# Four fills of the expert lists issued from ScalarE's queue instead of GpSimd's, and fewer register loads on TensorE in the unrolled slots

## The chip, the cores and the metric

The kernel runs on one core of a Trainium2 chip. The metric is the device time of one execution in microseconds (us); of several runs the median is given. The engines are called PE (TensorE), DVE (VectorE), ACT (ScalarE), POOL (GpSimd) and SP (SyncE). Each has its own instruction queue, and they wait for each other by semaphores. SP, ACT and POOL can issue transfers (DMAs).

## What is computed

A block of two layers over 8 sequences of 256 tokens with 256 features, in float32: chunked linear attention with per-head decay and a gate, then a mixture of 8 experts in which each token goes to one.

```python
x = x + attention(layernorm(x), log_decay, Wq, Wk, Wv, Wo, Wg1, Wg2, norm_w)   # 16 heads, chunks of 128
h = layernorm(x)
route = sigmoid(h @ router_w)                  # 8 experts
best, prob = argmax(route), max(route)
y = 0
for e in range(8):
    t = silu(h @ gate_w[e]) * (h @ up_w[e])    # 256 -> 512
    y = y + where(best == e, t @ down_w[e], 0) # 512 -> 256
out = x + y * prob
```

## The kernel before

**Stages.** A "pair" is one sequence, two tiles of 128 tokens; NP = 8. The attention runs pair by pair as a software pipeline written out by hand. At the end of each pair the tokens are written to `sorted_rows` in DRAM, a table with a list of rows for each expert, by indirect DMAs from POOL (`sort`, L472). A row is 267 words: the features, the mean, the root, the probability and the token's number.

**Slots.** The expert part works on 23 slots of 128 rows, each taken from one expert's list. Lists end in the middle of a slot, so behind the last token of each list 128 rows are filled with `pad_row` (zeros and a token number past the end, so that the store leaves them out). These are the eight fills: SP writes those of the even lists (`fill_ends` in SP's block, L332 to L337), POOL those of the odd ones (`fill_ends` in POOL's block, L358 to L364). Each fill loads the row number from `fill_row` into a register of the issuing engine and issues a DMA of 128 rows.

The first 5 slots (EARLY) are known from a table made after 6 pairs (`early_table`); the others from `late_table` (L1047 to L1061), which also writes `fill_row` (L1048). Slots 0 to 5 are unrolled and run on plain float32 weights; 6 to 22 run in a loop that splits the weights in two parts (`split`).

**One slot** passes these steps, each a small function that is called in a hand-written order in each engine's block. Increments of a semaphore count slots, so "xs1 has reached 3" says that x1_out of slots 0, 1 and 2 is done:

- SP `load_xs`: loads the slot's rows into `xs` (two buffers, called vx in the trace), L330. It waits until the steps that used the buffer two slots ago are done: up_ps, xsT_ps, few, xs1, and in the unrolled slots sg and hh. For slot 5 it also waits for the late table and for all fills: `filled` (SP's own), `filled_too` (the other four).
- PE `xs_turn` (L1485) transposes; ACT `xsT_out` (L651) copies the result out of PSUM.
- PE `gate2` (L1500) and `up2` (L1513): the two products, 4 matmul passes each of 512 columns. ACT `h_silu` (L672) is the silu of the first; DVE `hidden` (L1093) multiplies.
- ACT `x1_out` (L677) makes the residual; DVE `keep_few` (L1067, L1068) saves the probability and token number, after the store two slots ago has landed.
- PE `h_turn` (L1521), ACT `hT_out` (L682), PE `down` (L1536), DVE `combine` (L1100), POOL `store` (L478), an indirect DMA.

Weights of all experts lie in `w_exp`; which expert a slot has is in `slot_w`. `weights_of` (L252 to L256) waits for the table and loads the offset into a register of the engine. In the unrolled slots PE calls it in gate2, in up2 and in down, each for itself; in the loop `down_weights` calls it once ahead of the step.

Around the change the order on ACT is: hT_out(1), h_silu(2), x1_out(2), xsT_out(3), hT_out(2), h_silu(3). On POOL: sort of pair 6, store(0), sort of pair 7, fill_ends, store(1), store(2). On SP: load_xs of slots 0 to 4, fill_ends, load_xs(5), load_xs(6). On PE: gate2(2), counts, h_turn(1), up2(2), xs_turn(3), down(1), gate2(3), h_turn(2), up2(3), xs_turn(4), down(2), gate2(4), h_turn(3), up2(4), xs_turn(5), down(3), gate2(5).

Of the kernel before, what the change touches and what calls it, by code (L numbers as in the profile page):

```python
# [14 lines left out]
P = 128  # L15
# [19 lines left out]
def lightning_block(nc, x, log_decay, wq, wk, wv, wo, wg1, wg2, norm_w, router_w, gate_w, up_w, down_w, out):  # L35
# [3 lines left out]
    E, _, F = gate_w.shape  # L39
    T = B * N // P  # L40
    NP = B
    KC = D // P
# [4 lines left out]
    ROOM = B * N + P  # L47
# [14 lines left out]
    sorted_rows = nc.dram_tensor("sorted_rows", (ROWS, ROW), F32, kind="Internal").ap()  # L62

    with ExitStack() as ctx:
        def sb(name, shape, dt=F32):
            return ctx.enter_context(nc.sbuf_tensor(name, shape, dt))
# [6 lines left out]
        def sem(name):  # L73
            if name not in sems:
                sems[name] = ctx.enter_context(nc.semaphore(name))
            return sems[name]


        w_exp = sb("w_exp", [P, E * EW])
# [35 lines left out]
        pad_row = sb("pad_row", [P, ROW])  # L115
# [74 lines left out]
        fill_row = sb("fill_row", [1, E], I32)  # L190
# [6 lines left out]
        xsT = [q2[:], kd[:].rearrange("p (c t) -> p c t", c=KC)]  # L197
# [12 lines left out]
        SB = [S[:, 512 * j:512 * j + 512] for j in range(4)]  # L210
# [9 lines left out]
        def reached(eng, name, n):  # L220

            if n > 0:
                eng.wait_ge(sem(name), n)

        def settle(eng):
            eng.sem_inc(sem("waited"), 1)
# [21 lines left out]
        def split(s):  # L248

            return not s.known() or s.index() >= SPLIT  # L250

        def weights_of(eng, value_load, s):  # L252
            if s.known():
                eng.wait_ge(sem("slot_w"), 1 if s.index() < EARLY else 2)
                settle(eng)
            return value_load(slot_w[0:1, bass.ds(s.index(), 1)], min_val=0, max_val=(E - 1) * EW)  # L256
# [3 lines left out]
        def slot(n):  # L260
            return Slot(n // 2, n % 2)
# [85 lines left out]
        def _(pool):  # L347
# [7 lines left out]
            pool.wait_ge(sem("dist"), 1)  # L355
            nc.gpsimd.tensor_scalar(dist[:], dist[:], 0.0, None, ALU.max).then_inc(sem("dist"), 1)

            def fill_ends():  # L358
                pool.wait_ge(sem("fill_row"), 1)
                pool.wait_ge(sem("pad"), 2)  # L360
                for e in range(1, E, 2):
                    r = nc.gpsimd.value_load(fill_row[0:1, e:e + 1], min_val=0, max_val=E * ROOM - P)
                    settle(pool)
                    pool.dma_start(sorted_rows[bass.ds(r, P), :], pad_row[:, :]).then_inc(sem("filled_too"), 16)  # L364

            def heads_constants():
                nc.gpsimd.memset(same_head[:], 1.0).then_inc(sem("sh"), 1)
                blocks = same_head[:].rearrange("p (h d) -> p h d", d=HD)
                pool.wait_ge(sem("sh"), 1)
                nc.gpsimd.affine_select(out=blocks, in_=blocks, compare_op=ALU.is_ge, fill=0.0, base=0,  # L370
                                        pattern=[[-HD, HPC], [0, HD]], channel_multiplier=1).then_inc(sem("sh"), 1)
                pool.wait_ge(sem("sh"), 2)
                nc.gpsimd.affine_select(out=blocks, in_=blocks, compare_op=ALU.is_ge, fill=0.0, base=HD - 1,
                                        pattern=[[HD, HPC], [0, HD]], channel_multiplier=-1).then_inc(sem("sh"), 1)
# [131 lines left out]
            sort(NP - 2)  # L506
            store(slot(0))
            sort(NP - 1)
            fill_ends()
            store(slot(1))  # L510
            store(slot(2))
            store(slot(3))
# [9 lines left out]
        def _(act):  # L522
# [130 lines left out]
            held = {}  # L653
# [13 lines left out]
            def h_silu(s):  # L667
                ready(act, "gate2_ps", s)
                if s.known() and s.index() == 0:
                    reached(act, "pv", 4 * NP)  # L670
                freed(act, "hh", s)
                nc.scalar.activation(sg[s.half], SB[0], ACT.Silu, scale=xs[s.half][:, ROOT:ROOT + 1]).then_inc(sem("sg"), 1)  # L672

            def x1_out(s):
                landed(act, "xs_in", s)
                freed(act, "yo", s)
                nc.scalar.activation(x1[s.half], xs[s.half][:, 0:D], ACT.Identity, bias=xs[s.half][:, MEAN:MEAN + 1]).then_inc(sem("xs1"), 1)  # L677
# [58 lines left out]
            xsT_out(slot(2))  # L736
            hT_out(slot(1))
            h_silu(slot(2))
            x1_out(slot(2))
            xsT_out(slot(3))  # L740
            hT_out(slot(2))
# [493 lines left out]
        def _(pe):  # L1235
# [241 lines left out]
            def xs_turn(s):  # L1477
# [7 lines left out]
                    ins = nc.tensor.transpose(SB[3][:, c * P:(c + 1) * P], xs[s.half][:, c * P:(c + 1) * P], ident[:])  # L1485
                ins.then_inc(sem("xsT_ps"), 1)

            def gate2(s):
                w = None if split(s) else weights_of(pe, nc.tensor.value_load, s)
                ready(pe, "xsT", s)  # L1490
                if s.known() and s.index() == 0:
                    pe.wait_ge(sem("w_exp"), 16 * 3 * E)
                freed(pe, "sg", s, back=1)
                if split(s):
                    ready(pe, "g_high", s, extra=-SPLIT)
                    split_passes(SB[0], s, lambda c: slice(c * F, (c + 1) * F),
                                 lambda: ready(pe, "g_low", s, extra=-SPLIT)).then_inc(sem("gate2_ps"), 1)
                    return
                for c in range(KC):
                    ins = nc.tensor.matmul(SB[0], xsT[s.half][:, c, :], w_exp[:, bass.ds(w + c * F, F)],  # L1500
                                           start=(c == 0), stop=(c == KC - 1))
                ins.then_inc(sem("gate2_ps"), 1)

            def up2(s):
                w = None if split(s) else weights_of(pe, nc.tensor.value_load, s)
                freed(pe, "hh", s, back=1)
                if split(s):
                    ready(pe, "u_high", s, extra=-SPLIT)
                    split_passes(SB[1], s, lambda c: slice((KC + c) * F, (KC + c + 1) * F),
                                 lambda: ready(pe, "u_low", s, extra=-SPLIT)).then_inc(sem("up_ps"), 1)  # L1510
                    return
                for c in range(KC):
                    ins = nc.tensor.matmul(SB[1], xsT[s.half][:, c, :], w_exp[:, bass.ds(w + (KC + c) * F, F)],  # L1513
                                           start=(c == 0), stop=(c == KC - 1))
                ins.then_inc(sem("up_ps"), 1)

# [4 lines left out]
                    ins = nc.tensor.transpose(SB[2][:, c * P:(c + 1) * P], hh[s.half][:, c * P:(c + 1) * P], ident[:])  # L1521
                ins.then_inc(sem("hT_ps"), 1)

            held = {}

            def down_weights(s):
                held["w"] = weights_of(pe, nc.tensor.value_load, s)

            def down(s):
                w = held.pop("w") if "w" in held else weights_of(pe, nc.tensor.value_load, s)  # L1530
                ready(pe, "hT", s)
                freed(pe, "yo", s, back=1)
                if s.known() and s.index() == 0:
                    reached(pe, "og", NP)
                for c in range(FC):
                    ins = nc.tensor.matmul(OT[:, 0:D], hT[s.half][:, c, :], w_exp[:, bass.ds(w + GU + c * D, D)],  # L1536
                                           start=(c == 0), stop=(c == FC - 1))
                ins.then_inc(sem("down_ps"), 1)
# [130 lines left out]
```

## Time and profile before

| what | value |
|---|---|
| median of 3 runs | 283.31 us (283.02 to 283.65) |
| profiled execution: its time, its span | 284.46 us, 282.8 us |
| PE busy | 263.0 us (93% of the span) |
| DVE, ACT, POOL busy | 198.6, 143.9, 79.9 us |
| mean granted clock of TensorE | 0.986 |
| chain that ended last, by engine | PE 77%, DVE 7%, issue 7%, DMA 2%, ACT 2%, SP's queue 2% |

The span runs from the first to the last instruction of the profiled execution; its time is 1.7 us more. Matmuls are pipelined and their ends are modelled, so the busy time of PE says little by itself. "PEld" is the weight load of PE, "PEq", "SPq", "ACTq" the engines' sequencers, which work on registers, waits and DMA issues. "issue" is time in which an engine waited for nothing that the profile shows. The chain is followed backwards from the last instruction to what released each step.

### The profile page before, as it was taken

What the parts mean: (1) busy time and instruction counts of PE and PEld (TensorE: products, weight loads), DVE (VectorE), ACT (ScalarE), POOL (GpSimd) and SP (SyncE); (2) the same over time, 40 slices, a digit from 0 to 9 for tenths busy, and PEclk for the clock granted to TensorE, in tenths of its full rate; (3) what the DMA queues carried; (4) which work ended last, traced back from release to release, by engine and by line L of the source; (5) the groups of instructions that cost most, each with busy time, mean ns of one, the idle gap of its engine ahead of it and who ended that gap; (6) DMA issues with size and microseconds to landing.
All of it is one profiled execution on the core that took longest, in us unless ns stands there. A gap on an engine that the chain in (4) does not pass through costs nothing.

```text
span 282.8 us, 6878 instructions
## 1 busy us (share of the span) xinstructions
PE 263.0 (93%) x2048; PEld 209.0 (74%) x2049; DVE 198.6 (70%) x513; ACT 143.9 (51%) x304; POOL 79.9 (28%) x157
## 2 busy tenths in 40 slices
PE   5999999999999999997988997999999999999980
PEld 5897979787887978785635554588788788788860
DVE  7958487978888797869655612478868868868820
ACT  2654627355353537250234222577677577577530
POOL 5083113250606152413013721131131131121121
PEclk9999999999999999998999999999999999999996
DMA  7723304426181752341101341011111111121100
GB/s 203 249 76 118 129 3 127 134 104 198 46 257 39 263 165 100 131 133 42 42 0 40 135 157 57 20 61 52 29 58 39 28 54 35 42 65 40 35 0 0
DMA packets 18715, 24.78 MB, mean 88 GB/s; under 512 B 2769, under 2 KB 13410, under 8 KB 18690
## 3 DMA queue, kind: packets, MB, share of 16 engines
q1 hardware_dynamic: 15456, 19.18, 21.5%
q0 software_dynamic: 2112, 4.99, 4.9%
q10 hardware_dynamic: 1122, 0.30, 0.5%
q8 instruction: 14, 0.23, 0.3%
q14 instruction: 11, 0.09, 0.1%
HBM read 18.93 MB, written 6.45 MB: 90 GB/s over the span
## 4 chain that ended last, share of the span: by engine, by line
PE 77%; DVE 7%; issue 7%; DMA 2%; ACT 2%; SPq 2%; POOL 1%; DVEq 0%; ACTq 0%; POOLq 0%
PE OT L1536 12%; PE S L1241 8%; PE S L1337 6%; PE S L1468 6%; PE S L1471 6%; PE S L1474 6%; PE AO L1398 5%; PE OT L1362 4%; PE XT L1241 4%; PE S L1521 3%; DVE probs L880 3%; PE XT L1376 3%; PE AO L1414 2%; PE S L1500 2%; PE S L1290 2%
## 5 line engine op out<-in xcount | busy, mean ns | idle before, releaser
L478 POOL DMA_INDIRECT out<-kT,tok_u x23 | 24.9, 1085 | 90.0 <-DVE kT L1100 89.4
L1536 PE MATMUL OT<-w_exp,qb 128*128 x184 | 44.1, 382 | 1.3 <-ACT qb L682 0.8
L880 DVE TENSOR_TENSOR probs<-S,decay 128x1024 f32<-128x1024 f32 x32 | 37.8, 1218 | 4.6 <-PE S L1337 4.4
L1536 PEld LDWEIGHTS OT<-w_exp,qb 128*128 128x128 f32 x184 | 33.2, 190 | 6.1 <-issue 2.3
L1081 DVE TENSOR_TENSOR w_lo<-w_exp,w_hi 128x1024 fp32r<-128x1024 f32 x17 | 20.8, 1225 | 22.1 <-ACT w_hi L661 22.1
L661 ACT ACTIVATE w_hi<-w_exp 128x1024 fp32r x17 | 18.0, 1059 | 25.1 <-PE S L1474 25.1
L1468 PE MATMUL S<-w_hi,xT 128*128 128x512 f32 x68 | 25.5, 455 | 0.0
L682 ACT ACTIVATE qb<-S 128x512 f32<-128x512 f32 x23 | 13.5, 586 | 22.4 <-PE S L1521 22.4
L1093 DVE SCALAR_TENSOR_TENSOR probs<-S,vx,probs 128x512 f32<-128x512 f32 x23 | 17.1, 744 | 8.2 <-PE S L1513 6.6
L1471 PE MATMUL S<-w_hi,xT_low 128*128 128x512 f32 x68 | 21.4, 396 | 0.5 <-DVE xT_low L1073 0.5
L1362 PE MATMUL OT<-probs,vx 128*32 128x128 f32 x512 | 21.1, 288 | 0.4
L1474 PE MATMUL S<-w_lo,xT 128*128 128x512 f32 x68 | 21.4, 395 | 0.0
L1086 DVE TENSOR_TENSOR w_lo<-w_exp,w_hi 128x1024 fp32r<-128x1024 f32 x17 | 20.7, 1215 | 0.0
L551 ACT ACTIVATE qb<-XT,parity 128x512 f32<-128x512 f32 x16 | 10.1, 684 | 19.5 <-PE XT L1241 19.5
L1337 PE MATMUL S<-qb,kT 32*128 32x256 f32 x256 | 18.3, 399 | 1.8 <-DVE probs L880 1.8
L447 POOL TENSOR_TENSOR qd<-q,q_decay 128x256 f32<-128x256 f32 x8 | 5.9, 733 | 47.0 <-ACT q L552 47.0
L472 POOL DMA_INDIRECT sorted_rows<-pay,pos x16 | 16.4, 1024 | 8.8 <-issue 8.5
L665 ACT ACTIVATE w_hi<-w_exp 128x1024 fp32r x17 | 17.9, 1055 | 0.0
L1362 PEld LDWEIGHTS OT<-probs,vx 128*32 128x32 f32 x512 | 12.8, 113 | 6.6 <-DVE probs L880 2.7
L1398 PE MATMUL AO<-w_o,onT 128*128 128x265 f32 x64 | 16.0, 389 | 0.0
L672 ACT ACTIVATE probs<-S,vx 128x512 f32<-128x512 f32 x23 | 15.7, 682 | 0.6 <-PE S L1500 0.6
L1100 DVE SCALAR_TENSOR_TENSOR kT<-OT,few,xn 128x256 f32<-128x256 f32 x23 | 11.1, 483 | 6.6 <-PE OT L1536 6.0
(245 smaller groups left out, 580.3 us busy)
## 6 DMA issues: line engine op xcount, KB each, us to landing
w_exp<-in_L_ffn_gate_w SPq DMA_DIRECT2D x8, 512.0 KB, 3.6
w_exp<-in_L_ffn_up_w SPq DMA_DIRECT2D x8, 512.0 KB, 5.2
w_exp<-in_L_ffn_down_w SPq DMA_DIRECT2D x8, 512.0 KB, 6.5
vx<-sorted_rows SPq DMA_DIRECT2D x23, 134.0 KB, 2.1
xin<-in_L_attn_x SPq DMA_DIRECT2D x8, 256.0 KB, 2.7
sorted_rows<-pad_row POOLq DMA_DIRECT2D x5, 134.0 KB, 2.4
sorted_rows<-pad_row SPq DMA_DIRECT2D x4, 134.0 KB, 2.7
out<-kT,tok_u POOLq DMA_INDIRECT x23, 2.5
```

The source lines that it names most:

```text
L478: pool.indirect_dma_start(out=out_rows, out_offset=bass.IndirectOffsetOnAxis(ap=tok_u[s.half][:, 0:1], axis=0), in_=yo[s.half], in_offset= ...
L880: nc.vector.tensor_tensor(probs[t][:, c, :, :].rearrange("p (j a) s -> p j (a s)", a=2), S[:, :].rearrange("p (j x) -> p j x", j=4)[:, :, ...
L1081: nc.vector.tensor_tensor(wx_lo[:, 0:KC * F], w_exp[:, bass.ds(held["w"], KC * F)], wx_hi[:, 0:KC * F].bitcast(F32), ALU.subtract).then_in ...
L1086: nc.vector.tensor_tensor(wx_lo[:, KC * F:GU], w_exp[:, bass.ds(held["w"] + KC * F, KC * F)], wx_hi[:, KC * F:GU].bitcast(F32), ALU.subtra ...
L1241: ins = nc.tensor.matmul(dst, lhs, rhs, start=(i == 0), stop=(i == len(pairs) - 1))
L1337: ins = nc.tensor.matmul(SB[j][:, c * 2 * P:(c + 1) * 2 * P], kT[p % 2][r, c, t * P:(t + 1) * P], qb[p % 2][r, :, c, t * P:(t + 1) * P], s ...
L1362: ins = nc.tensor.matmul(OT[32 * j:32 * j + 32, cols], vx[p % 2][:, t, c * QS + j, a, :], probs[t][:, c, 2 * j + a, :], start=(a == 0 and ...
L1398: ins = nc.tensor.matmul(o[:, 0:AW], onT[:, c, t * P:(t + 1) * P], w_o[:, c, :], start=(c == 0), stop=(c == KC - 1))
L1468: nc.tensor.matmul(dst, xs_hi[s.half][:, c, :], wx_hi[:, cols(c)], start=(c == 0), stop=False)
L1471: nc.tensor.matmul(dst, xs_lo[s.half][:, c, :], wx_hi[:, cols(c)], start=False, stop=False)
L1474: ins = nc.tensor.matmul(dst, xs_hi[s.half][:, c, :], wx_lo[:, cols(c)], start=False, stop=(c == KC - 1))
L1536: ins = nc.tensor.matmul(OT[:, 0:D], hT[s.half][:, c, :], w_exp[:, bass.ds(w + GU + c * D, D)], start=(c == 0), stop=(c == FC - 1))
```

## The change

The POOL function `fill_ends` with its call is removed. A function of the same name is added in ACT's block and called behind h_silu(2), ahead of x1_out(2). It issues the same four fills. On PE the register that gate2 has loaded for an unrolled slot is kept in a dictionary `held` and used by up2 and down of that slot. In the loop and behind it the register loads are what they were.

```diff
@@ gpsimd
-            def fill_ends():
-                pool.wait_ge(sem("fill_row"), 1)
-                pool.wait_ge(sem("pad"), 2)
-                for e in range(1, E, 2):
-                    r = nc.gpsimd.value_load(fill_row[0:1, e:e + 1], min_val=0, max_val=E * ROOM - P)
-                    settle(pool)
-                    pool.dma_start(sorted_rows[bass.ds(r, P), :], pad_row[:, :]).then_inc(sem("filled_too"), 16)
...
             sort(NP - 1)
-            fill_ends()
             store(slot(1))
@@ scalar
+            def fill_ends():
+                act.wait_ge(sem("pad"), 2)
+                act.wait_ge(sem("fill_row"), 1)
+                for e in range(1, E, 2):
+                    r = nc.scalar.value_load(fill_row[0:1, e:e + 1], min_val=0, max_val=E * ROOM - P)
+                    act.dma_start(sorted_rows[bass.ds(r, P), :], pad_row[:, :]).then_inc(sem("filled_too"), 16)
...
             hT_out(slot(1))
             h_silu(slot(2))
+            fill_ends()
             x1_out(slot(2))
@@ tensor
+            held = {}
+
             def gate2(s):
-                w = None if split(s) else weights_of(pe, nc.tensor.value_load, s)
+                if s.known() and not split(s):
+                    held[s.index()] = weights_of(pe, nc.tensor.value_load, s)
...
-                    ins = nc.tensor.matmul(SB[0], xsT[s.half][:, c, :], w_exp[:, bass.ds(w + c * F, F)],
+                    ins = nc.tensor.matmul(SB[0], xsT[s.half][:, c, :], w_exp[:, bass.ds(held[s.index()] + c * F, F)],
...
             def up2(s):
-                w = None if split(s) else weights_of(pe, nc.tensor.value_load, s)
...
-                    ins = nc.tensor.matmul(SB[1], xsT[s.half][:, c, :], w_exp[:, bass.ds(w + (KC + c) * F, F)],
+                    ins = nc.tensor.matmul(SB[1], xsT[s.half][:, c, :], w_exp[:, bass.ds(held[s.index()] + (KC + c) * F, F)],
...
-            held = {}
-
             def down_weights(s):
-                held["w"] = weights_of(pe, nc.tensor.value_load, s)
+                if not s.known() or s.index() not in held:
+                    held["next"] = weights_of(pe, nc.tensor.value_load, s)
 
             def down(s):
-                w = held.pop("w") if "w" in held else weights_of(pe, nc.tensor.value_load, s)
+                w = held[s.index()] if s.known() and s.index() in held else held["next"]
```

## Rows read from the trace of the kernel before

**Rows 1.** What PE waited for, whole span: us in total, times, longest.
```profile
PE S L1500 <- issue: 1.1, 2, 0.7
...
PE OT L1536 <- issue: 0.6, 1, 0.6
```

**Rows 2.** Timeline of PE, 150 to 182 us: start, us, line, tiles.
```profile
161.85 1.88 PE L1500 MATMUL S<-w_exp,kd 128*128 x4
...
170.00 1.88 PE L1513 MATMUL S<-w_exp,q 128*128 x4
```

**Rows 3.** Chain of work that ended last, 158 to 183 us: start, us, what.
```profile
157.99 0.16 DVE fill_row L1048
...
161.97 0.07 DVE tok_u L1068
...
162.32 0.35 SPq L330
...
162.78 0.28 SPq L336
...
163.51 0.36 SPq L337
...
166.91 2.90 DMA sorted_rows<-pad_row
...
170.79 2.23 DMA vx<-sorted_rows
...
173.50 0.56 issue
...
178.48 0.47 ACTq L256
```

**Rows 4.** Line L364, POOL's fills: ns min/median/max, first and last start.
```profile
L364 POOL DMA_DIRECT2D sorted_rows<-pad_row x4: 539/554/610, 160.2 to 163.4; - x4
...
DMA to landing us min/median/max: 2.1/2.3/2.6
```

**Rows 5.** Timeline of POOL and DVE, 158 to 185 us.
```profile
164.24 1.02 POOL L478 DMA_INDIRECT out<-kT,tok_u  x1 [0.33 <-issue]
...
169.14 0.17 DVE L1067 COPY few<-vx 128x2 f32<-128x2 f32 x1 [2.46 <-DMA out<-kT,tok_u]
```

**Rows 6.** Lines L336 and L337, SP's fills: load, issue, landing.
```profile
L336 SPq TENSOR_LOAD <-fill_row x4: 270/276/357, 162.8 to 166.1; - x4
...
L337 SPq DMA_DIRECT2D sorted_rows<-pad_row x4: 332/338/363, 163.5 to 166.9; - x4
...
DMA to landing us min/median/max: 2.1/2.7/2.9
```

**Rows 7.** Timeline of the start, 0 to 16 us: DMA issues.
```profile
0.89 0.54 ACTq L523 DMA_DIRECT2D ld_one<-in_L_attn_log_decay  x1
...
1.92 0.46 SPq L294 DMA_DIRECT2D w_exp<-in_L_attn_Wk  x1
...
2.46 0.45 ACTq L526 DMA_DIRECT2D w_exp<-in_L_attn_Wo  x1
```

**Rows 8.** Timeline of ACT, 140 to 185 us.
```profile
158.39 0.60 ACT L682 ACTIVATE qb<-S 128x512 f32<-128x512 f32 x1 [3.95 <-PE S L1521]
...
159.45 0.51 ACT L677 ACTIVATE xn<-vx 128x256 f32<-128x256 f32 x1
...
178.24 0.60 ACT L682 ACTIVATE qb<-S 128x512 f32<-128x512 f32 x1 [4.32 <-PE S L1521]
```

**Rows 9.** PE's timeline, then windows: busy of PE, PEld, DVE, ACT, POOL; clock; DMA.
```profile
130.56 1.15 PE L1337 MATMUL S<-qb,kT 32*128 32x256 f32 x16 [1.76 <-DVE probs L880]
...
130.00:135.00 5.00, 4.44 (x58) 3.43 (x59) 4.83 (x15) 0.63 (x1) 1.67 (x4) 0.67 0.15 55
...
132.00:133.00 1.00, 1.00 (x28) 0.95 (x24) 0.97 (x5) 0.00 (x0) 0.18 (x1) 0.50 0.37 137
...
172.00:174.00 2.00, 0.44 (x2) 0.20 (x2) 0.90 (x3) 0.38 (x1) 0.00 (x0) 1.00 0.33 119
```

## The prediction

> **What bounds the kernel now.** I read the page first, for the chain of work that ended last: PE holds by far most of it (the table above), and idle time of other engines costs nothing by itself. Then I looked for the places where PE is not what is waited for, and which of them the diff touches. The whole diff acts between 138 and 180 us, where the attention part ends and the first six slots of the expert part (0 to 5, unrolled) run. In the list of what PE waited for, all the PE idle time that a register load can explain is in two lines: 1.1 us before L1500 in two places, and 0.6 us before L1536 in one [rows 1]. The other large idle time of PE in this stretch is the 1.18 us from the end of up2(4), 170.00 + 1.88 = 171.88, to 173.06 [rows 2], when xs_turn(5) transposes what the load of slot 5 has brought.
>
> Next I followed the chain through that stretch in order of time [rows 3]. The reader is to see that from 162 to 173 us it holds no PE work at all: it runs on SP's queue. keep_few(2) ends at 162.04 on DVE, SP issues the load of slot 4 at 162.32, then its own four fills from 163.51 to 166.91, waits 2.90 us until the last has landed, issues the load of slot 5 at 170.79, which takes 2.23 us, and at 173.06 PE turns it. At 173.50 comes 0.56 us of "issue" and, at 174.06, down(3). So the stretch is bounded by a queue of transfers on SP. The four fills that the change moves are not in the chain: GpSimd issued its last at 163.4 and they land within 2.6 us [rows 4], by 166.0, while SP's last one lands at 169.8. The load of slot 5 waits for both sets, and SP's is the late one.
>
> **Part 1, the fills leave GpSimd.** Behind them GpSimd issues store(1), at 164.24 [rows 5]; it can now go earlier, by at most the time the fills take. keep_few(3) on DVE waits for that store, and it ran at 169.14 [rows 5]. SP needs keep_few(3) for the load of slot 5, but needed the fills of 169.8 longer. So this gain reaches nobody: zero. If SP's fills landed early, the value of store(1) would be at most the 0.7 us between the two.
>
> **Part 2, the fills arrive on ScalarE.** Each is a register load, some register operations and a DMA issue. On SP one load takes 276 ns and the issue 338 [rows 6], and with the gaps between them one fill follows another every 1.13 us (3.40 us from the first issue to the fourth [rows 3]). For ScalarE the trace has the load of another table, 0.47 us at 178.48 where the engine had been without one [rows 3], and I take SP's 0.28 for the three that follow the first. Of DMA issues on ScalarE it has some only at the start of the kernel: 0.54 and 0.45 us, where SP beside it needed 0.46 [rows 7]. So ScalarE's issue lies between SP's for the same transfer (0.34) and its own longest (0.54). I take SP's plus 0.03, since side by side the mean of ScalarE's two is that far above SP's.
>
> When do they start? The sequencer works ahead of the engine: with hT_out(4) started at 178.24 [rows 8], it was loading a register for the step behind h_silu(5) at 178.48, 0.24 later [rows 3]. The same places in slot 2: hT_out(1) starts at 158.39, so the first load starts at 158.63. fill_row was written at 158.15 [rows 3], so there is no wait for it. From load to issue SP needs 0.73 (162.78 to 163.51 [rows 3]); with a first load of 0.47 instead of 0.28 that is 0.92, so first issue 159.55, fourth 3.40 later at 162.95, done with 0.36 + 4 x 0.03 at 163.4.
>
> What is queued behind? x1_out(2), then xsT_out(3), of which the first ran at 159.45 [rows 8] and the second once PE had turned slot 3. x1_out(2) now starts near 163.5 and ends near 164.0; xsT_out(3) ends near 164.3. Two engines wait for these:
> - SP. load_xs(4) waits for xs1 to reach 3, and the third increment is x1_out(2). Until now this was met at 159.96, long before keep_few(2). Now it is the last condition, met at 164.0. With 0.28 from condition to issue, as from 162.04 to 162.32, the load of slot 4 is issued at 164.28 instead of 162.32: 1.96 us later. All of SP's fills stand behind it and shift alike.
> - PE. gate2(3) waits for xsT(3) and ran at 161.85 [rows 2]. It now starts near 164.4, 2.55 later, and the PE work after it up to the end of up2(4), 171.88, is done at 174.43.
>
> The last of SP's fills took 2.90 us to land where the median is 2.7 and the least 2.1 [rows 6]. It then shared the engines with store(1) and with fills close behind GpSimd's; both are now earlier, so I take the median, a gain of 0.20. The load of slot 5 lands 1.96 - 0.20 = 1.76 later, at 174.8. PE is there at 174.43 and waits 0.35: the SP queue stays the bound, with PE close behind.
>
> **Part 3, registers loaded once.** Eleven loads go: up2 of slots 0 to 5 and down of slots 0 to 4 now use the register of gate2. The load in gate2 stays, and both of the idle times before L1500 belong to gate2 (slots 1 and 2), so nothing of the 1.1 us is won. The up2 loads, and those of down in slots 0, 1, 2 and 4, lie under matmuls. down(3) follows a stall, with an empty PE queue, and the 0.56 us of "issue" before it is its load [rows 1, 3]. All of it goes, if a stall still stands there, as I expect: -0.56. The least is 0, if the stall vanishes.
>
> **Sum**, at the start of down(3): +1.96 - 0.20 - 0.56 = +1.20 us. Behind that point chain and work are what they were (gate2(5) loads its register under down(3)), so the shift reaches the end. The profiled execution had a span of 282.8 and 284.46 in all, which is 1.15 above the median of the runs, 283.31. Added to the profiled execution the sum gives a span of 284.0 and 285.7; to the median, **284.5 us**.
>
> Bounds of this case. Upper: each issue on ScalarE 0.54 instead of 0.37 gives 4 x 0.17 = 0.7, so +1.9. Lower: a first load of 0.28 and a landing of 2.1 bring SP's load early, but then PE is the bound: its arrival at 174.43 - 0.19 = 174.24 is 1.18 past 173.06, less 0.56 gives +0.6. So 283.9 to 285.2.
>
> **Two rules of the Trainium skill.** A register load took SP 276 ns [rows 6]. The page "DMA: Bandwidth & Descriptors", section "Latency and other measured facts", gives a floor of about 600 ns for such a load. By that the four loads would add 0.3 us each and the time would be near 285.7; the trace has 0.28 on SP and 0.47 on ScalarE, so it disagrees and the trace decides. A fill from GpSimd landed 2.3 us after its issue, one from SP 2.7 [rows 4, 6]. The same page of the Trainium skill, section "Issuing engines are not separate DMA queues", says that all issuers share the same 16 DMA engines and that using several only saves issue time. By that rule the move can win at most GpSimd's issue time, which part 1 prices at zero. Another section of that page of the Trainium skill ("Issuing engine by pattern") calls transfers issued from SP or ScalarE generally faster than GpSimd's; these landings do not bear that out, and landing earlier would win nothing here.
>
> **Rivals.**
> - *The clock falls.* PE now idles some 2.4 us before gate2(3) (162.0 to 164.4). In this trace PE stood still for 1.76 us up to 130.56, and soon after, from 132 to 133, the granted clock was 0.50, the 1.2 GHz level; 1.7 us of idle time in two parts around 173 left it at 1.00 [rows 9]. An idle time of 2.4 is longer than both. From 130 to 135 the mean was 0.67, so the fall took 0.33 x 5 = 1.65 us of full clock. PE would then reach xs_turn(5) at 174.43 + 1.65 = 176.1, be the bound, and the sum is 3.0 - 0.56 = +2.5: 285.8. Against it: a fall does not follow each idle, and the work around this one is dense.
> - *ScalarE's DMA issue is much dearer*, for instance because it waits until h_silu(2), which is busy up to x1_out(2)'s start of 159.45 [rows 8], is done. That puts all 0.7 to 1 us later, +2.0 to +2.2 and 285.4.
> - *The costs cancel.* If a fill takes ScalarE some 0.8 to 0.9 us, SP's load of slot 4 comes 0.6 to 0.9 late, and landing and saved load make good most of it: about 283.3. Nothing of the kind stands in the rows.
> - *Faster.* The move is free if x1_out(2) ends before keep_few(2), at 162.04. Its engine time is 0.5, so four fills have 158.63 to 161.5, 0.73 each: just the 1.13 of SP without the issue itself. Below that period the -0.56 of down(3) and the -0.20 stand alone and the time is 282.6. It needs a DMA issue that costs ScalarE's sequencer nothing, and the least shown is 0.45 [rows 7].
> - That the change doesn't do what it says can be left out: the wait on xs1 and the order on ScalarE are in the code.
>
> **Chances.** Forecast 0.50; clock 0.30; dear issue 0.07; cancel 0.08; faster 0.05. A measurement of this kernel can tell about 0.2%, 0.57 us, from no change; both ends of the first three cases are above it. Slower 0.87, same 0.08, faster 0.05. The range leaves out the last two cases and the top of the clock's: 283.9 to 285.9.
>
> **What would show it.** In the profile after: four fills on ScalarE's queue from 159.5 to 163.4; x1_out(2) near 163.5; SP's load of slot 4 near 164.3, now released by an activation of L677's kind; an idle time of PE of over 2 us before L1500 near 162 to 164, released by xsT_out; PE still waiting for the load of slot 5, near 174.8, for less than 1.2 us; no "issue" before L1536 of slot 3; and a granted clock of 1.00 from 160 to 180. The prediction is wrong if ScalarE's fills follow each other in under 0.9 us, if the load of slot 4 still goes out near 162.3, or if the clock falls.

## The result, and the profile after

The changed kernel took 285.41 us (median of 5 runs, 284.91 to 285.44), the kernel before 283.31 (median of 5, 282.83 to 283.65): a ratio of 1.0065, interval 1.0046 to 1.0083. The change costs 2.1 us of the median. The forecast was 284.5 in a range of 283.9 to 285.9, slower with a chance of 0.87. So the sign was right and the time lay in the range, but it lay near the price of a rival, the falling clock (285.8), and not at the likeliest case.

The profiled execution took 285.41 us in all, its own median, with a span of 283.7 and a mean granted clock of 0.983. That of before was 1.15 above its median. 0.56 of this had been lost already ahead of the stretch at issue: hT_out(1) starts at 157.83 in after, and at 158.39 in before [rows 8]. The two executions already differ by as much at 130 us, ahead of anything that the change touches. I therefore read each later time of after as that time plus 0.56 when I hold it against the prediction.

The timeline of ScalarE in after (start, us, line, tiles; in brackets the idle time before and what ended it) shows the moved fills on ScalarE's queue and both steps behind them, where [rows 8] had x1_out(2) at 159.45:

```profile
157.83 0.60 ACT L680 ACTIVATE qb<-S 128x512 f32<-128x512 f32 x1 [4.00 <-PE S L1522]
158.32 0.68 ACT L663 ACTIVATE probs<-S,vx 128x512 f32<-128x512 f32 x1
158.87 3.68 ACTq L670 DMA_DIRECT2D sorted_rows<-pad_row  x4
162.66 0.51 ACT L675 ACTIVATE xn<-vx 128x256 f32<-128x256 f32 x1 [3.66 <-DVE kT L1099]
163.08 0.36 ACT L642 ACTIVATE kd<-S 128x256 f32<-128x256 f32 x1
```

The queries of L669 and L670 give the price of one fill on ScalarE (duration in ns as min/median/max, first and last start):

```profile
L669 ACTq TENSOR_LOAD <-fill_row x4: 287/337/475, 158.0 to 161.5; - x4
...
L670 ACTq DMA_DIRECT2D sorted_rows<-pad_row x4: 343/362/401, 158.9 to 162.2; - x4
```

x1_out(2) (L675) starts 0.1 after the last issue. The 3.66 us of idle time before it are put down to DVE by the profile; its real cause is the queue in front of it, which is in the lines above. The chain of work that ended last shows it too. The stretch that ran over SP's transfers in before [rows 3] now runs over ScalarE's loads and issues, and from there over PE alone:

```profile
157.98 0.47 ACTq L669
...
158.87 0.40 ACTq L670
...
160.00 0.38 ACTq L670
...
161.17 0.34 ACTq L670
...
162.21 0.34 ACTq L670
...
163.08 0.37 ACT kd L642
...
163.58 2.75 PE S L1502 x4
...
175.44 1.73 PE OT L1536 x8
```

PE's timeline in after, where the reader is to see the idle time before gate2(3) (L1502), and what the matmuls right behind it take:

```profile
163.58 2.75 PE L1502 MATMUL S<-w_exp,kd 128*128 x4 [2.12 <-ACT kd L642]
166.12 1.06 PE L1522 MATMUL S<-ident,probs 128*128 128x128 f32 x4
166.97 2.42 PE L1514 MATMUL S<-w_exp,kd 128*128 x4
...
171.18 1.88 PE L1502 MATMUL S<-w_exp,q 128*128 x4
...
175.06 0.38 PE L1484 MATMUL S<-ident,vx 128*128 128x128 f32 x2
175.27 1.89 PE L1536 MATMUL OT<-w_exp,qb 128*128 x8
```

gate2(3) takes 2.75 us, gate2(4) with the same matmuls 1.88. The windows of the same stretch (width, then busy time of PE, PEld, DVE, ACT and POOL, the granted clock, the DMA share and GB/s) give the reason:

```profile
162.00:164.00 2.00, 0.42 (x1) 0.30 (x2) 0.00 (x0) 0.78 (x2) 0.99 (x1) 1.00 0.41 141
164.00:165.00 1.00, 1.00 (x3) 0.41 (x2) 0.00 (x0) 0.00 (x0) 0.00 (x0) 0.82 0.50 141
165.00:168.00 3.00, 3.00 (x8) 1.58 (x7) 0.00 (x0) 0.79 (x2) 0.00 (x0) 0.50 0.45 154
168.00:169.00 1.00, 1.00 (x4) 0.47 (x3) 0.00 (x0) 0.78 (x2) 0.00 (x0) 0.97 0.29 103
```

After an idle time of 2.12 us PE resumed at the full clock, and within a microsecond the granted clock went to 0.50, the 1.2 GHz level, until 168. The loss is 0.18 + 3 x 0.50 + 0.03 = 1.7 us of PE at full clock.

SP's timeline in after gives the other limit: the load of slot 4 (first line) and SP's own fills.

```profile
163.56 0.34 SPq L330 DMA_DIRECT2D vx<-sorted_rows  x1
164.74 3.66 SPq L337 DMA_DIRECT2D sorted_rows<-pad_row  x4
172.63 0.36 SPq L330 DMA_DIRECT2D vx<-sorted_rows  x1
```

The last fill, issued at 168.06, took 3.6 us to land (median of the four 2.0), and the load of slot 5 went out at 172.63. With the median of such loads, 2.1, it is there near 174.7, and PE turned slot 5 at 175.06 without a wait. So in this execution the two bounds lie some 0.3 us apart: at the full clock PE would have been ready 1.7 us earlier, but would then have waited for slot 5 until 174.7. That is why this profile alone can't say what the clock cost.

### The profile page after: what moved, and what is told of

It is laid out like the page before. It is cut to its first block, busy times and chain, and to the rows that moved or that the text cites. A ratio compares the mean times of both kernels' runs of the same rounds, so it can differ in the third digit from the quotient of the medians.

```text
span 283.7 us, 6834 instructions
## 1 busy us (share of the span) xinstructions
PE 263.9 (93%) x2048; PEld 209.0 (74%) x2049; DVE 198.6 (70%) x513; ACT 143.8 (51%) x304; POOL 77.5 (27%) x153
## 4 chain that ended last, share of the span: by engine, by line
PE 81%; DVE 6%; issue 6%; ACT 2%; ACTq 1%; POOL 1%; DVEq 0%; POOLq 0%
PE OT L1536 12%; PE S L1240 8%; PE S L1336 6%; PE S L1467 6%; PE S L1470 6%; PE S L1473 6%; PE AO L1397 5%; PE OT L1361 4%; PE XT L1240 4%; PE S L1522 4%; PE S L1502 4%; DVE probs L879 3%; PE XT L1375 3%; PE AO L1413 2%; PE S L1289 2%
## 5 line engine op out<-in xcount | busy, mean ns | idle before, releaser
L1522 PEld LDWEIGHTS S<-ident,probs 128*128 128x128 f32 x92 | 11.8, 144 | 5.2 <-issue 2.7
```

## The experiments

Theory A, the prediction's first case: ScalarE's fills hold up x1_out(2), by it SP's load of slot 4, and SP's queue sets the end. Theory B, its clock rival: they hold up xsT_out(3), PE idles over 2 us, and the clock falls, so that PE sets the end. The expectations use other letters: their theory T has both delays and the clock, S has SP's delay alone (as A), P has PE's delay and the clock alone (as B), and D has the transfers themselves in SP's way; Q is the bound by SP's queue, R and G are on the registers. The kernel before, run beside them, took 283.46 us (23 runs), 283.18 (30 runs) and 283.58 (27 runs) in the three groups, which are E1 to E4, E5 to E8 and E9 to E12. The middle group ran on another chip than the other two, so across groups the ratios to the kernel before are the better measure. A ratio of 0.001 is 0.28 us.

### E1 and E2: each half of the change alone

E1 is the kernel before with the registers loaded once (the fills stay on GpSimd); E2 has the four fills on ScalarE and the old register loads. The diff of E1:

```diff
             def gate2(s):
-                w = None if split(s) else weights_of(pe, nc.tensor.value_load, s)
+                if s.known() and not split(s):
+                    held[s.index()] = weights_of(pe, nc.tensor.value_load, s)
...
             def up2(s):
-                w = None if split(s) else weights_of(pe, nc.tensor.value_load, s)
...
             def down(s):
-                w = held.pop("w") if "w" in held else weights_of(pe, nc.tensor.value_load, s)
+                w = held[s.index()] if s.known() and s.index() in held else held["next"]
```

and of E2, in ScalarE's program:

```diff
             h_silu(slot(2))
+            fill_ends()
             x1_out(slot(2))
```

> The registers are loaded once, the fills stay on GpSimd. Theory T (two delays on ScalarE's queue, one for SP, one for PE, and a clock that falls in PE's idle time): the 0.56 us of issue before down(3) goes and nothing else, so 282.7 us (ratio 0.998), PE idle before xs_turn(5) as before. Rival R (holding registers costs PE something): 283.3 or slower.

Measured: 283.42 us (282.99 to 285.54), ratio 0.9996, interval 0.9984 to 1.0007. A gain of 0.7 was expected; none is there. E1's profiled execution was its slowest run, 285.54. There the gap of 0.56 before down(3) [rows 3] is gone, as said. But the load of slot 5 left SP only at 171.02 (first line), PE waited 1.88 us for it where before had 1.18, and the clock fell behind that (granted 0.50 from 174 to 177):

```profile
171.02 1.84 SPq L330 DMA_DIRECT2D vx<-sorted_rows  x2
```

```profile
173.19 0.44 PE L1485 MATMUL S<-ident,vx 128*128 128x128 f32 x2 [1.88 <-DMA vx<-sorted_rows]
173.47 3.16 PE L1537 MATMUL OT<-w_exp,qb 128*128 x8
```

The eight matmuls of down(3) take 3.16 us where they otherwise take 1.9. So this one slow execution is explained, but not the median.

> The fills are on ScalarE as in the changed kernel, PE loads its registers as in the kernel before. Theory T: PE reaches xs_turn(5) after the load of slot 5 has landed, as in the changed kernel's profile, so the load before down(3) lies under matmuls and the time is that of the changed kernel within 0.3 us: 285.2 to 285.6 (ratio 1.007). Rival (a stall stands there and the saved load was worth 0.56 us in the changed kernel too): 285.9 or more (ratio 1.009).

Measured: 285.41 us (284.24 to 286.5), ratio 1.0074, interval 1.0053 to 1.0094. The move alone is the whole loss. E2's profiled execution was its fastest, 284.24, and has the same idle time with no fall behind it (the second line is the window behind it, as above; the last is down(3)):

```profile
163.44 1.98 PE L1499 MATMUL S<-w_exp,kd 128*128 x4 [2.12 <-ACT kd L642]
...
165.00:168.00 3.00, 3.00 (x13) 1.71 (x12) 0.39 (x1) 1.75 (x4) 0.00 (x0) 1.00 0.47 156
...
174.10 1.99 PE L1535 MATMUL OT<-w_exp,qb 128*128 x8 [0.49 <-issue]
```

So the same 2.12 us of idle time is followed by a fall in one execution and not in another. Without it E2 is at 284.24, 0.8 above before's median and near the forecast; its median is 1.2 higher. A part of the expectation failed: PE did not wait for slot 5 here, and yet a gap of 0.49 us stands before down(3), where the old register load was to lie under matmuls.

### E3, E4 and E5: the place in ScalarE's queue

The fills are moved back in ScalarE's program, all else as in after: behind x1_out(2) (E3), behind xsT_out(3) but ahead of x1_out(2) (E4), or behind both (E5). In this order:

```diff
-            fill_ends()
             x1_out(slot(2))
+            fill_ends()
             xsT_out(slot(3))
```

```diff
+            xsT_out(slot(3))
             fill_ends()
             x1_out(slot(2))
-            xsT_out(slot(3))
```

```diff
-            fill_ends()
             x1_out(slot(2))
             xsT_out(slot(3))
+            fill_ends()
```

> The changed kernel with x1_out(2) ahead of the four fills; xsT_out(3) stays behind them. SP's load of slot 4 goes out near 162.3 again, PE still idles about 2 us before gate2(3). Theory T: only the delay for PE is left, with the fall of the clock it sets the end alone: 284.9 to 285.3 (ratio 1.006); in an execution whose clock doesn't fall 283.9. Rival S (the delay of SP's load and fills is what costs, PE's idle time is hidden): 282.8 to 283.3 (ratio 0.999). Rival D (the transfers of ScalarE's queue hold up SP's fills, wherever x1_out stands): 285.4, as the changed kernel.

Measured: 284.2 us (283.28 to 284.82), ratio 1.0021, interval 1.0008 to 1.0035.

> The changed kernel with xsT_out(3) ahead of the four fills and x1_out(2) behind them. gate2(3) runs on time, but the fills start only when xsT_out(3) is under way, 1.7 us later, so x1_out(2) ends near 165.7 and SP's load of slot 4 goes out 3.7 us late, all of SP's fills and the load of slot 5 with it. Theory T: +3.7 less 0.56 for down(3), 286.4 (ratio 1.011), with a stall of PE of about 2 us before xs_turn(4) and one before xs_turn(5). Rival P (PE's idle time before gate2(3) and the clock are all of the cost): 282.8 to 283.3. Rival D: 285.4.

Measured: 286.44 us (285.98 to 286.85), ratio 1.0103, interval 1.0084 to 1.0123, as theory T had it.

> The changed kernel with the four fills behind xsT_out(3), so that neither x1_out(2) nor xsT_out(3) waits for them. They take ScalarE from about 160.4 to 165.0, where hT_out(2) is due at 164.2 and is needed at 166.0. Theory T (the cost of the change is its place in ScalarE's order): back to the kernel before, 283.3 to 283.5, since holding the registers alone measured 283.4; PE waits for the load of slot 5 as before. Rival D (ScalarE's transfers hold up SP's fills and the load of slot 5): 284.0 or more.

Measured: 283.27 us (281.67 to 285.83), ratio 1.0008, interval 0.9981 to 1.0035.

E5 has the same transfers from the same engine, a little later, and its median is back at the time of before, though its twelve runs spread more (two took 285.6 and 285.8). So the loss comes from the two steps behind the fills, not from the transfers. E3 and E4 then separate the two. E4's load of slot 4 went out only at 165.51, where after had it at 163.56, since x1_out(2) now stands behind xsT_out(3) and the fills; PE's timeline of E4 has two waits for transfers and none for ScalarE (the windows are those behind the two waits):

```profile
167.60 0.44 PE L1484 MATMUL S<-ident,vx 128*128 128x128 f32 x2 [2.25 <-DMA vx<-sorted_rows]
...
176.01 0.44 PE L1484 MATMUL S<-ident,vx 128*128 128x128 f32 x2 [2.34 <-DMA vx<-sorted_rows]
...
167.00:172.00 5.00, 4.40 (x19) 3.17 (x20) 0.64 (x4) 0.40 (x2) 0.80 (x1) 1.00 0.36 121
175.00:180.00 5.00, 3.99 (x17) 2.78 (x18) 0.48 (x1) 0.38 (x1) 0.40 (x1) 1.00 0.17 48
```

Both idle times are longer than the 2.12 us of after, and the granted clock stayed at 1.00 behind both.

In E3 the load of slot 4 is on time again (162.46), and PE's timeline shows only the other half:

```profile
163.95 1.98 PE L1502 MATMUL S<-w_exp,kd 128*128 x4 [1.80 <-ACT kd L642]
...
173.74 0.40 PE L1484 MATMUL S<-ident,vx 128*128 128x128 f32 x2
```

Here 1.80 us of idle time cost some 0.6 us against the kernel before. Against E5 it is 0.9 by the medians and 0.4 by the ratios, whose intervals overlap. It costs less than 1.80 because PE waited 1.18 us for slot 5 in before [rows 2], which takes up part of the delay. The profiled execution shows no fall after it. E3 fell between what the two theories expected of it.

### E6: the idle time of PE filled with matmuls

After, with eight matmuls of the identity on PE ahead of gate2(3) (16 in the trace), whose output nobody reads. The work on ScalarE and SP is untouched.

```diff
             down(slot(1))
+            keep_busy(8)
             gate2(slot(3))
```

> The changed kernel with 8 matmuls of 128x128 (about 1.7 us, into a bank nobody reads any more) on PE ahead of gate2(3), in its idle time. Theory T (the clock that falls after that idle time costs the changed kernel part of its time): the granted clock stays 1.00 from 162 to 170 and the load of slot 5 becomes the bound again, 284.5 to 284.9, 0.5 to 0.9 under the changed kernel's 285.4. Rival (the fall is hidden under the wait for the load of slot 5): 285.4 as before. If the added matmuls outlast the wait for xsT(3), later than 285.4.

Measured: 283.69 us (283.45 to 284.64), ratio 1.0023, interval 1.0009 to 1.0038, against 285.41 of after. PE's timeline:

```profile
161.81 1.95 PE L1418 MATMUL AO<-ident 128*128 128x128 f32 x16
164.09 1.98 PE L1507 MATMUL S<-w_exp,kd 128*128 x4 [0.33 <-ACT kd L642]
...
173.89 0.38 PE L1489 MATMUL S<-ident,vx 128*128 128x128 f32 x2
```

gate2(3) starts no earlier, useless work has been added, and the kernel is 1.7 us faster by the medians, 1.2 by the ratios (1.0065 and 1.0023, intervals apart). The windows of this profile show the full clock:

```profile
160.00:170.00 10.00, 9.67 (x49) 7.07 (x48) 3.21 (x13) 2.73 (x6) 1.09 (x2) 1.00 0.46 153
```

Under theory A this edit could have won nothing, since ScalarE and SP do what they did. So in the changed kernel the clock has a part in the loss, 1.2 to 1.7 of the 2.1 us. The mean granted clocks agree: in four of the five runs of after it was 0.983 to 0.985, in none of the 80 runs of the kernel before or the eleven of E6 below 0.986. The time is less than was expected (284.5 to 284.9), because I had taken SP's queue as a floor close below. In this profile SP waited 1.3 us behind its last issue for the fills, where it waited 3.1 in after, and PE turned slot 5 without a wait. E12 below repeats the edit with the old register loads and wins much less.

### E7 and E8: SP's fills ahead of the load of slot 4

In before SP waits, with its four fills queued behind, for keep_few(2) at 162. The other way to cut the stall is to issue them ahead of that load. The fills of the odd lists stay on GpSimd.

```diff
-            for n in range(EARLY):
+            for n in range(EARLY - 1):
                 load_xs(slot(n))
             fill_ends()
-            for n in range(EARLY, FIRST + 1):
+            for n in range(EARLY - 1, FIRST + 1):
```

E7 has registers loaded once, E8 the loads of before.

> The fills stay on GpSimd, the registers are loaded once, and SP issues its four fills ahead of the load of slot 4 instead of behind it. fill_row is ready at 158.15 and SP has nothing to do until 162.0, so the fills go out from 158.9 to 162.4, the load of slot 4 near 163.3 (1.0 us later, landing at 165.5, just ahead of xs_turn(4) at 165.7), and the load of slot 5 waits for keep_few(3) at 169.4 instead of the fills. Theory Q (the SP queue of load 4, four fills and load 5 bounds this stretch): PE's stall before xs_turn(5) of 1.2 us goes, 281.7 to 282.3 (ratio 0.995). Rival (slot 4's load comes too late, or keep_few(3) is as late as the fills): 283.2 to 283.6.

Measured: 282.9 us (282.69 to 283.52), ratio 0.9997, interval 0.9983 to 1.001. The gain that was expected of the shorter queue (281.7 to 282.3) is missed; no gain is measured.

> As e7_sp_fills_first, but PE loads its registers in gate2, up2 and down as in the kernel before. It tells what holding the registers is worth where the stall ahead of down(3) is short. Theory: 0.3 to 0.6 us more than e7_sp_fills_first, as the load before down(3) shows after even a short stall. Rival (the register loads are worth nothing, as the 283.4 of the registers alone suggests): equal to e7_sp_fills_first within 0.2 us.

Measured: 285.37 us (283.79 to 286.5), ratio 1.0086, interval 1.0052 to 1.0121.

The stall before slot 5 is gone in both, and the one that takes its place is before slot 4: the last fill delays that load to 163.96 (164.12 in E8). From PE's timelines, E7 first, then E8:

```profile
166.30 0.44 PE L1485 MATMUL S<-ident,vx 128*128 128x128 f32 x2 [0.70 <-DMA vx<-sorted_rows]
```

```profile
166.78 0.44 PE L1485 MATMUL S<-ident,vx 128*128 128x128 f32 x2 [1.11 <-DMA vx<-sorted_rows]
167.78 1.99 PE L1536 MATMUL OT<-w_exp,qb 128*128 x8 [0.56 <-issue]
```

The old loads cost 2.5 us here, of which the profile shows 0.56 as a gap. E8's six runs make two groups: three at 283.8 to 284.6 with a mean clock of 0.990 to 0.995, three at 286.1 to 286.5 with 0.982 or 0.983. In the second group the clock is lower by about 0.01, and 0.01 of 285 us is 2.9, so that could account for the distance between the groups, 2.2. It need not: E4's runs took 285.98 us at a mean clock of 0.982 and 286.44 at 0.992. That the clock falls because the gap follows right behind a stall is my reading, and no run isolates it. The only profile is of the first group; it also lacks a fall at 131 to 135 us, ahead of all of this, that eight of the fourteen profiles have and that costs 1.1 us (see the choice between SP's queue and PE's clock, below).

### E9 and E10: three fills ahead, one behind

As E7, but the fourth fill goes behind the load of slot 4, so that nothing holds that load up. E9 has registers loaded once, E10 the old loads.

```diff
-            fill_ends()
+            fill_ends((0, 2, 4))
+            load_xs(slot(EARLY - 1))
+            fill_ends((6,))
```

> The fills stay on GpSimd, the registers are loaded once, and SP issues three of its four fills ahead of the load of slot 4 (first 158.9, third done at 161.5) and one behind it. The load of slot 4 then goes out as in the kernel before, near 162.3, and the last fill at 163.5, landed by 167, so that neither xs_turn(4) nor xs_turn(5) waits. Theory Q (the SP queue bounds this stretch; part of it is luck of landing times, since e7 gained only 0.3 us at the median where the profile showed 1.4): 282.2 to 282.7, below e7's 282.9. Rival (the landing times of the fills don't matter at the median): 283.2 to 283.4.

Measured: 281.97 us (281.82 to 282.49), ratio 0.9945, interval 0.9925 to 0.9965: 1.6 us below the kernel before beside it, and below both kernels of the case. SP's timeline, and then PE's, with no stall left before slot 4 or slot 5:

```profile
159.18 2.70 SPq L337 DMA_DIRECT2D sorted_rows<-pad_row  x3
162.81 0.36 SPq L330 DMA_DIRECT2D vx<-sorted_rows  x1
164.08 0.33 SPq L337 DMA_DIRECT2D sorted_rows<-pad_row  x1
167.43 5.57 SPq L330 DMA_DIRECT2D vx<-sorted_rows  x2
```

```profile
165.47 0.38 PE L1487 MATMUL S<-ident,vx 128*128 128x128 f32 x2
...
171.29 0.38 PE L1487 MATMUL S<-ident,vx 128*128 128x128 f32 x2
```

The load of slot 5 leaves at 167.43 where before had 170.79 [rows 3].

> As e9_three_ahead, with the register loads of the kernel before. Theory G (a register load costs PE time only after a stall, where its queue has run dry): no stall is left, so equal to e9_three_ahead within 0.2 us. Rival (each load costs some time wherever it stands): 0.5 us or more above e9_three_ahead.

Measured: 283.59 us (282.79 to 284.94), ratio 1.0002, interval 0.9985 to 1.0019. This is a miss: the same time as E9 was expected, since E9 has no stall behind which a register load would show. E10's profile does have one. Its load of slot 4 left at 162.73, as early as E9's, and took 3.7 us until PE could turn it, where E9's was there by 165.47:

```profile
166.46 0.44 PE L1487 MATMUL S<-ident,vx 128*128 128x128 f32 x2 [0.88 <-DMA vx<-sorted_rows]
167.46 1.99 PE L1538 MATMUL OT<-w_exp,qb 128*128 x8 [0.56 <-issue]
```

So in E10 a slow transfer and then the gap stand in the path. The gap is the registers' doing; the slow transfer of one execution is not, as far as this trace shows. Of the 1.6 us between E9 and E10 only the 0.56 is accounted for. E10 also says what E9's gain needs: with the old registers the new order of SP's queue wins nothing (1.0002), and the registers alone win nothing either (E1); only both together win 1.6 us.

### E11 and E12: which register loads matter

E11 is the kernel before with a single change, down taking the register of gate2, while up2 still loads its own. E12 is E6 (fills on ScalarE, PE kept busy) with the old register loads. The core of E11, and then of E12 against E2:

```diff
-                w = held.pop("w") if "w" in held else weights_of(pe, nc.tensor.value_load, s)
+                w = held[s.index()] if s.known() and s.index() in held else held["next"]
```

```diff
+            keep_busy(8)
             gate2(slot(3))
```

> The kernel before, in which only down uses gate2's register; up2 loads its own again, and the fills stay on GpSimd. Holding both measured 283.4 where 282.7 was expected. If the loss is in up2, this one gives 282.7 to 282.9. If the gain before down(3) is given back by later landings or by the clock, it gives 283.2 to 283.5.

Measured: 283.83 us (282.64 to 284.85), ratio 1.0011, interval 0.9994 to 1.0027. As in E1, the gap before down(3) is gone from the profile (wait for slot 5 1.14, down(3) 0.27 behind the start of xs_turn(5)) and the time isn't less.

> The fills on ScalarE, the register loads of the kernel before (as e2_move_only, 285.4), and the 8 matmuls in PE's idle time (as e6_busy_pe, 283.7). Theory T: the clock doesn't fall, 283.7 plus the 0.5 us of issue before down(3) that e2's profile showed, 284.2. Rival (the register loads are worth nothing here): 283.7.

Measured: 284.92 us (283.81 to 286.83), ratio 1.0058, interval 1.0036 to 1.008. Against E6 the old loads cost 1.2 us by the medians and 1.0 by the ratios, though its profile shows no wait for slot 4 or slot 5. It was expected at 284.2.

The other comparison limits what E6 shows. Against E2, which lacks only the added matmuls, E12 is 0.5 us faster (1.0074 and 1.0058, intervals overlapping), where E6 won 1.2 to 1.7 on after by the same edit. From gate2(2) to down(3) the profile of E12 takes 18.78 us and that of E2, in which the clock did not fall either, 19.13. Why the edit wins so much less here is open.

## Why the prediction was right or wrong

**What bounds the kernel.** Right for the profile of before, where the stretch of 162 to 173 us hung on SP's queue. In part right for the time: E9 changes that queue's order and the registers and wins 1.6 us, but the order alone (E10: 1.0002) and the registers alone (E1: 0.9996) win nothing.

**Part 1, GpSimd.** Right: store(1) went out at 162.87 instead of 164.24 [rows 5], and nobody gained by it.

**Part 2, ScalarE.** The working held to a few tenths. The first load took 0.47, as taken; the issue 0.34 to 0.40 (taken: 0.37); the chain's issues of L670 follow each other in 1.13, 1.17 and 1.04 us (taken: 1.13). With 0.56 added for the earlier start, the load of slot 4 is at 164.12 (predicted 164.28) and gate2(3) at 164.14 (predicted 164.4); the idle time is 2.12 (predicted 2.4). The rivals of a dear and of a cheap issue are refuted by L670's rows, and with them the case in which the costs cancel and the one that is faster.

The Trainium skill's page "DMA: Bandwidth & Descriptors", section "Latency and other measured facts", has a floor of about 600 ns for a register load. ScalarE's took 287 to 475 ns, so the trace disagrees here too. The same page of the Trainium skill, section "Issuing engine by pattern", calls SP and ScalarE generally faster than GpSimd. ScalarE's fills landed in 1.9 us at the median and GpSimd's had taken 2.3 [rows 4], so the landings now agree with it; but nobody waited for these fills, so it was worth nothing.

**The landing of the last fill.** Mis-sized. I took the median of before's four, 2.7, for a gain of 0.20; it was 3.6. Over the fourteen profiles the slowest of SP's four fills took from 2.0 to 3.6 us. Three or four landings of one execution don't give a price to a tenth of a microsecond.

**The choice between SP's queue and PE's clock.** This is the step that failed. The prediction had SP's queue as the bound, with PE waiting 0.35 us for slot 5 and a clock of 1.00, and put 0.30 on the clock. In after PE didn't wait for slot 5, and some 3.4 us at the 1.2 GHz level stood right behind the idle time. The rival's price, 1.65 us, fits the windows (1.7) and, at its upper end, E6 (1.2 to 1.7), and its time, 285.8, is nearer to 285.41 than the 284.5 of the first case. That the stated range held both is luck as far as the mechanism goes.

Whether 0.30 was too low a chance, the runs leave open. In the changed kernel the fall seems to be the usual case, by the mean clocks given at E6. But the length of an idle time doesn't tell whether a fall follows. In the stretch of the slots, 2.12 us (after) and 1.88 (E1) were followed by one; 2.12 (E2), 1.80 (E3), 2.25 and 2.34 (E4) were not. And the place that the prediction read its rule from [rows 9] goes both ways. All fourteen profiles have that idle time, 1.76 or 1.77 us. In the eight in which it ended by 130.75, before and after among them, the clock then fell to 0.50; in the six in which it ended from 130.86 on it did not, as in E9:

```profile
131.35 1.15 PE L1339 MATMUL S<-qb,kT 32*128 32x256 f32 x16 [1.76 <-DVE probs L882]
...
130.00:135.00 5.00, 3.41 (x70) 2.60 (x70) 4.83 (x16) 0.63 (x1) 2.46 (x4) 1.00 0.15 57
```

From the end of that idle time to gate2(0) it is 9.4 to 9.5 us with the fall and 8.4 without. So a fall that some profiles have and others have not, worth 1.1 us, lies ahead of everything that was changed here, and no experiment holds it still.

**Part 3, registers.** The place was right: the gap of 0.56 before down(3) is gone in after, E1 and E11. The sum's term was not. Alone it moves the time by nothing that can be measured (E1 0.9996, E11 1.0011), where 0.56 would be a ratio of 0.998, just outside both intervals. In company it is worth more than its gap: 2.5 us between E7 and E8, 1.6 between E9 and E10, 1.0 to 1.2 between E6 and E12. But it is worth nothing that can be measured between after and E2, which have the same median. The gap stands behind a stall in E8 and E10, and without one in E2. Why E1 and E11 win nothing is open; no experiment here holds the landings still, and they vary by more than the term.

**The sum.** At the start of down(3) after stands at 175.27 and before at 174.06: +1.21, or +1.77 from the same start of the stretch. The +1.20 of the prediction met the first number by accident, since it had no clock in it and had 0.56 for the registers. The shift then nearly stays, as predicted: the span of after is 0.9 longer than that of before. The rest of the 2.1 us at the median, 1.15, is that before's profiled execution was itself that much above its median; the 0.56 at the start is one half of it.

**What would show it.** Of the signs named, the fills, x1_out(2), SP's load, the idle time and the missing "issue" came as told. The wait for slot 5 and the clock of 1.00 did not, and the text had named a falling clock as what would make it wrong.

**Not tried.** The wait of load_xs(4) on x1_out(2) was not taken away by itself, as that would be a race; E3 to E5 move what it waits for instead.

## What to carry to other kernels

A DMA issue on a compute engine's queue costs that engine its issue time plus its register load, here 1.1 us for each transfer whose address is in a register; list the steps queued behind it and, for each, the other engines that wait for them. Price an idle time of PE of about 2 us twice: once as time, and once for the clock, which took another 1.2 to 1.7 us in the changed kernel. One fall, or one idle time without a fall, is no rule for the next: the same idle time went both ways here. To shorten a queue that is the bound, first look for the time in which it waits with work behind it: E9 issued three fills within SP's own wait. But the order alone won nothing, and 1.6 us only together with the saved register loads on PE, so test both and each.

## What the runs showed of the hardware

- The same idle time of PE, 2.12 us, was followed by over 3 us at the 1.2 GHz level in after and by none in E2; 2.25 and 2.34 us in E4 were followed by none. An idle time of 1.76 us at another place was followed by a fall in eight of fourteen profiles. Eight matmuls without use, put into the idle time, made after 1.2 to 1.7 us faster, and E2 0.5, which is not clear of noise.
- A register load from SBUF took ScalarE 0.29 to 0.48 us and SP 0.27 to 0.36 [rows 6]; with its register operations and the issue of a DMA at a register's address it holds ScalarE's queue for 1.04 to 1.17 us.
- The slowest of four like transfers of 134 KB, issued by the same queue at the same point, landed 2.0 us after its issue in E12 and 3.6 us in after. No run settles what makes the difference.
